# A gated cross-attention and expert kernel: three rotating expert banks, a regrouped step, constant low halves on VectorE

## The edit

The six small transfers of gates, biases and weights and the one of similarity weights become two, packed on the host into `cols` and `rows`. The transpose bank of x and the row-maximum bank share one bank, the gate logits go to the bank of the other transposes, and the bank that becomes free is a third expert bank. In the step, TensorE takes the second half of the projection after slot 0 and the attention product after the transposes; ScalarE, VectorE and GpSimd change their order likewise. The low halves of the constant weights are formed on VectorE. Products of the identity matrix are added at the start, and an early Exp on a single element.

```diff
-        bank_e = bank("bank_e")
+        bank_er = bank("bank_er")
         bank_h = bank("bank_h")
-        bank_r = bank("bank_r")
-        bank_m = [bank("bank_m0"), bank("bank_m1")]
+        bank_m = [bank(f"bank_m{p}") for p in range(3)]
...
@@ tensor
-                    if n >= 2:
-                        before = divmod(n - 2, UNITS)
+                    if n >= 3:
+                        before = divmod(n - 3, UNITS)
...
+            def idle_products(n):
+                for _ in range(n):
+                    pe.matmul(bank_m[2][:, 0:P], ident[:, :], ident[:, :], start=True, stop=True)
             pe.wait_ge(s_ident, 1)
+            idle_products(8)
...
-                    pe.wait_ge(s_f_hi, b + 1)
-                    pe.wait_ge(s_f_lo, b + 1)
-                    (the 6 products of f with wqv)
                 slot(s, 0)
                 if has(s - 2):
                     b = s - 2
+                    pe.wait_ge(s_f_hi, b + 1)
+                    pe.wait_ge(s_f_lo, b + 1)
+                    (the 6 products of f with wqv)
                     pe.wait_ge(s_eT, b + 1)
                     pe.wait_ge(s_wp, b + 1)
...
-                if has(s - 1):
-                    (the 6 products of bank_h)
                 if t >= 0:
                     (transposes of h)
                 if has(s + 1):
...
+                    wait(pe, s_batt, b - 1)
                     (transposes of e, now to bank_er)
+                if s == -1:
+                    idle_products(2)
+                if s == 0:
+                    idle_products(5)
+                if has(s - 1):
+                    (the 6 products of bank_h)
+                if s > B:
+                    slot(s, 1)
                 if t >= 0:
                     pe.wait_ge(s_hT, t + 1)
                     (gate logits, now to bank_t)
+                if s <= B:
+                    slot(s, 1)
...
@@ scalar
-                act.dma_start(wsim_cols[:, :], ...)      (and six more)
+            act.dma_start(cols[:, :], small_cols).then_inc(s_cols, 16)
+            act.dma_start(rows[:, :], small_rows.partition_broadcast(P)).then_inc(s_rows, 16)
+            act.wait_ge(s_zero, 1)
+            act.activation(act_one[:, :], act_zero[:, :], ACT.Exp)
...
-                if has(s):
+                if has(s) and s > 0:                     (in step 0: after the copies eT and qT)
                     act.wait_ge(s_rinv, s + 1)
                     wait(act, s_aT_tr, s)
                     act.activation(a_norm[:, :], a_exp[:, :], ACT.Copy, scale=a_rinv[:, s:s + 1]).then_inc(s_a, 1)
...
-                (hq_hi before the copies hT, eT and qT; f_hi before slot 1)
+                (hq_hi after them; f_hi after slot 1)
...
@@ vector
+                if has(s + 1) and s >= 1:
+                    sum_w1(s + 1)                        (was behind wp)
...
+                if s == 1:
+                    dve.wait_ge(s_wqv_split, 1)
+                    dve.tensor_tensor(wqv_lo[:, :, :], wqv[:, KD:3 * KD, :], wqv_hi[:, :, :].bitcast(F32),
+                                      ALU.subtract).then_inc(s_wqv_split, 1)
                 slot(s, 2)
                 slot(s, 3)
+                for u in wexp_splits.get(s, ()):
+                    dve.wait_ge(s_wexp_hi, u + 1)
+                    dve.tensor_tensor(wexp_lo[:, :, u * UW:(u + 1) * UW], unit_weights(u),
+                                      wexp_hi[:, :, u * UW:(u + 1) * UW].bitcast(F32), ALU.subtract).then_inc(s_wexp_lo, 1)
...
@@ gpsimd
-                if s == 1:
-                    pool.wait_ge(s_wqv_split, 1)
-                    low(wqv_lo[:, :, :], wqv[:, KD:3 * KD, :], wqv_hi[:, :, :], s_wqv_split)
...
-                for u in wexp_splits.get(s, ()):
-                    pool.wait_ge(s_wexp_hi, u + 1)
-                    low(wexp_lo[:, :, u * UW:(u + 1) * UW], unit_weights(u), wexp_hi[:, :, u * UW:(u + 1) * UW], s_wexp_lo)
```

More of the change, by code:

```diff
@@ L100, in gated_cross_attention_moe @@
         ident = sb("ident", [P, P])
[L101 to L104, removed]
+        cols = sb("cols", [P, 3 * KD + KD * E])
+        rows = sb("rows", [P, 3 + 2 * D])
+        wsim_cols = cols[:, 0:3 * KD]
+        wg = cols[:, 3 * KD:3 * KD + KD * E].rearrange("q (k e) -> q k e", k=KD)
+        gates = rows[:, 0:2]
+        bsim = rows[0:L, 2:3]
+        w1_rows = rows[0:L, 3:3 + D]
+        bqv_rows = rows[0:L, 3 + D:3 + 2 * D]
+        act_zero = sb("act_zero", [1, 1])
+        act_one = sb("act_one", [1, 1])
         tg = sb("tg", [P, 2])
-        bqv_rows = sb("bqv_rows", [L, D])
         tgb = sb("tgb", [L, D])
@@ L184, in gated_cross_attention_moe @@
         bank_q = bank("bank_q")
-        bank_e = bank("bank_e")
+        bank_er = bank("bank_er")
         bank_h = bank("bank_h")
-        bank_r = bank("bank_r")
-        bank_m = [bank("bank_m0"), bank("bank_m1")]
-        LG_COL = 128
-        s_small = sem("s_small")
-        s_wsim = sem("s_wsim")
+        bank_m = [bank(f"bank_m{p}") for p in range(3)]
+        MT_COL = KD * L
+        LG_COL = CT * L
+        s_cols = sem("s_cols")
+        s_rows = sem("s_rows")
+        s_zero = sem("s_zero")
         s_wqv = sem("s_wqv")
@@ L292, in load_wexp @@
                                  w_exp[2 * u:2 * u + 2, k * P:(k + 1) * P, :].rearrange("e q n -> q e n")).then_inc(s_wexp[u], 16)
-            rows = out.rearrange("b l d -> (b l) d")
+            out_rows = out.rearrange("b l d -> (b l) d")
             def repack(b):
@@ L312, in store @@
                     sp.wait_ge(s_o, t + 1)
-                sp.dma_start(rows[t * P:(t + 1) * P, :], xt[t % TR][:, :]).then_inc(s_out[t % TR], 16)
+                sp.dma_start(out_rows[t * P:(t + 1) * P, :], xt[t % TR][:, :]).then_inc(s_out[t % TR], 16)
             load_x(0)
@@ L369, in slot @@
                     for k in range(KD):
-                        mm = split_product(bank_m[n % 2][:, :],
+                        mm = split_product(bank_m[n % 3][:, :],
                                            (hT_hi[t % HR][:, k, :], hT_lo[t % HR][:, k, :]),
@@ L391, in _ @@
                     wait(pe, s_hT, sum(1 for f_ in front if f_ < s))
+                    wait(pe, s_idx, sum(1 for f_ in front if f_ < s))
                     for i in range(CT):
@@ L396, in _ @@
                     wait(pe, s_batt, b)
-                    wait(pe, s_idx, sum(1 for f_ in front if f_ < s))
-                    pe.transpose(bank_r[:, 0:L], m[:, b:b + 1].to_broadcast([L, P]), ident[0:L, 0:L]).then_inc(s_mT_tr, 1)
+                    pe.wait_ge(s_qT, min(s + 1, B))
+                    pe.transpose(bank_er[:, MT_COL:MT_COL + L], m[:, b:b + 1].to_broadcast([L, P]), ident[0:L, 0:L]).then_inc(s_mT_tr, 1)
                 if has(s - 2):
@@ L408, in _ @@
                                       (wqv_hi[:, k, :], wqv_lo[:, k, :]), k == 0, False)
+                slot(s, 0)
+                if has(s - 2):
+                    b = s - 2
                     pe.wait_ge(s_f_hi, b + 1)
@@ L443, in _ @@
                     wait(pe, s_qT, b)
+                    wait(pe, s_batt, b - 1)
                     for k in range(KD):
-                        mm = pe.transpose(bank_e[:, k * L:(k + 1) * L], e[b % 3][:, k * P:(k + 1) * P], ident[0:L, 0:L])
+                        mm = pe.transpose(bank_er[:, k * L:(k + 1) * L], e[b % 3][:, k * P:(k + 1) * P], ident[0:L, 0:L])
                     mm.then_inc(s_eT_tr, 1)
-                slot(s, 1)
+                if s == -1:
[3 more added lines that the diff above has]
+                if has(s - 1):
+                    b = s - 1
+                    pe.wait_ge(s_aT, b + 1)
+                    pe.wait_ge(s_c[b % 2], 16 * (b // 2 + 1))
+                    wait(pe, s_hq_lo, b)
+                    for k in range(KD):
+                        for i in range(CT):
+                            mm = pe.matmul(bank_h[:, k * L:(k + 1) * L], c_in[b % 2][:, i, k * P:(k + 1) * P], aT[:, i, :],
+                                           start=i == 0, stop=i == CT - 1)
+                    mm.then_inc(s_av, 1)
+                if s > B:
+                    slot(s, 1)
                 if t >= 0:
                     pe.wait_ge(s_hT, t + 1)
[L450 to L453, removed]
                     for k in range(KD):
-                        mm = pe.matmul(bank_r[:, LG_COL:LG_COL + E], hT[t % 2][:, k, :], wg[:, k, :], start=k == 0, stop=k == KD - 1)
+                        mm = pe.matmul(bank_t[:, LG_COL:LG_COL + E], hT[t % 2][:, k, :], wg[:, k, :], start=k == 0, stop=k == KD - 1)
                     mm.then_inc(s_lg, 1)
+                if s <= B:
+                    slot(s, 1)
                 slot(s, 2)
@@ L471, in slot @@
                     for j in range(2):
-                        ins = act.activation(o_act[t % 2][:, 2 * (u - 1) + j, :], bank_m[n % 2][:, j * D:(j + 1) * D], ACT.Copy,
+                        ins = act.activation(o_act[t % 2][:, 2 * (u - 1) + j, :], bank_m[n % 3][:, j * D:(j + 1) * D], ACT.Copy,
```

(107 more changed lines are left out.)

27 lines of the change are left out of this document (4 added, 23 removed).

## The computation

```python
Sim = (xn @ w1)[:, :, None] + (c @ w2)[:, None, :] + einsum('bid,bjd->bij', xn * w3, c) + b_sim
A = softmax(Sim, axis=2)
hq = einsum('bij,bjd->bid', A, c)
Batt = softmax(max(Sim, axis=2), axis=1)
hc = einsum('bi,bid->bd', Batt, xn)[:, None, :]
x = x + tanh(g_xattn) * (concat([xn, hq, xn * hq, xn * hc]) @ W_qv + b_qv)     # xn = layernorm(x)
top_w, top_idx = top_k(softmax(layernorm(x) @ Wg), 2), divided by their sum
x = x + tanh(g_ffn) * sum_of_two(top_w * (layernorm(x) @ We[top_idx]))
```

## Where the time went without the edit

| | |
|---|---|
| median of 3 runs | 407.58 us (407.02 to 408.63) |
| profiled execution, its span | 406.41 us, 404.6 us |
| TensorE (PE) busy | 364.5 us, 90% |
| VectorE (DVE), ScalarE (ACT), GpSimd (POOL) busy | 299.8, 208.2, 221.5 us |
| granted TensorE clock, mean | 0.996 |
| PE and DVE busy in 0 to 20 us | 7.4 and 5.2 us |
| the same, 20 to 60 us | 30.9 and 32.5 us |
| the same, 60 to 80 us | 16.5 and 15.1 us (granted clock 0.91) |
| the same, 80 to 340 us | 249.9 and 200.9 us |
| the same, 340 to 405 us | 59.9 and 46.1 us |

### One profiled run, no edit

One profiled execution on the slowest core, in us unless ns is written; L12 is line 12 of the kernel. 1 busy time (PEld: TensorE's weight loads), 2 busy tenths in 40 slices (PEclk: granted clock), 3 DMA queues, 4 the chain that ended last, 5 costly groups with the idle time before them and its releaser, 6 DMA issues.

```text
span 404.6 us, 7373 instructions
## 1 busy us (share of the span) xinstructions
PE 364.5 (90%) x2056; PEld 300.9 (74%) x2056; DVE 299.8 (74%) x1087; ACT 208.2 (51%) x597; POOL 221.5 (55%) x284
## 2 busy tenths in 40 slices
PE   2576879798998999999999999898999999999995
PEld 1264668586887888787888888686878878888874
DVE  1377899577785898888867867787775678777666
ACT  3375556364555656555565456454555556534240
POOL 1255444744556465747545564746536664647573
PEclk9999999899999999999999999999999999999999
DMA  6864533242322333332333233332322332200000
GB/s 150 259 193 141 166 96 101 74 121 74 100 96 89 116 98 112 113 112 75 99 108 86 87 100 112 112 113 61 104 86 84 103 101 65 62 27 24 26 26 26
DMA packets 30455, 39.44 MB, mean 97 GB/s; under 512 B 4176, under 2 KB 26416, under 8 KB 30416
## 3 DMA queue, kind: packets, MB, share of 16 engines
q1 hardware_dynamic: 28688, 38.74, 31.8%
q10 hardware_dynamic: 1728, 0.24, 0.4%
HBM read 31.63 MB, written 3.67 MB: 87 GB/s over the span
## 4 chain that ended last, share of the span: by engine, by line
PE 44%; DVE 20%; issue 15%; POOL 12%; ACT 5%; DMA 3%; SPq 0%; DVEq 0%; POOLq 0%; ACTq 0%
PE bank_m L352 21%; PE bank_q L352 6%; PE bank_s L385 6%; DVE wp L694 4%; PE bank_h L429 4%; PE bank_q L420 4%; DVE s_junk L634 3%; DMA x_in<-in_x 3%; POOL o_pair L750 2%; ACT o_act L472 2%; DVE xt L573 2%; POOL rstd L773 2%; PE bank_t L393 1%; DVE f L704 1%; POOL rstd L794 1%
## 5 line engine op out<-in xcount | busy, mean ns | idle before, releaser
L352 PE MATMUL bank_m<-wexp_hi,hT_hi 128*128 128x512 f32 x224 | 94.7, 423 | 13.9 <-DVE xt L573 8.4
L472 ACT ACTIVATE o_act<-bank_m,w 128x256 f32<-128x256 f32 x162 | 67.0, 470 | 56.9 <-PE bank_m L352 56.8
L352 PE MATMUL bank_m<-wexp_lo,hT_hi 128*128 128x512 f32 x224 | 89.0, 397 | 0.0
L352 PE MATMUL bank_m<-wexp_hi,hT_lo 128*128 128x512 f32 x224 | 88.8, 396 | 0.0
L352 PEld LDWEIGHTS bank_m<-wexp_hi,hT_hi 128*128 128x128 f32 x224 | 42.4, 189 | 24.6 <-DVE xt L573 9.9
L385 PE MATMUL bank_s<-cT,qT 128*112 128x375 f32 x128 | 49.3, 509 | 10.2 <-ACT qT L535 10.2
L750 POOL TENSOR_TENSOR o_pair<-o_act 128x512 f32<-128x512 f32 x27 | 35.5, 1315 | 32.2 <-ACT o_act L472 32.2
L429 PEld LDWEIGHTS bank_h<-aT,c_in 125*128 125x128 f32 x384 | 48.0, 192 | 2.7 <-ACT aT L491 0.7
L352 PEld LDWEIGHTS bank_m<-wexp_lo,hT_hi 128*128 128x128 f32 x224 | 42.4, 189 | 10.1
L429 PE MATMUL bank_h<-aT,c_in 125*128 125x112 f32 x384 | 47.9, 274 | 0.3 <-ACT aT L491 0.3
L352 PEld LDWEIGHTS bank_m<-wexp_hi,hT_lo 128*128 128x128 f32 x224 | 42.6, 190 | 6.0
(11 more groups left out here) (88 smaller groups left out, 843.3 us busy)
## 6 DMA issues: line engine op xcount, KB each, us to landing
cT<-in_ctx_t SPq DMA_DIRECT2D x32, 375.0 KB, 3.8
c_in<-in_ctx SPq DMA_DIRECT2D x32, 375.0 KB
x_in<-in_x SPq DMA_DIRECT2D x32, 112.0 KB, 2.3
out_x<-xt SPq DMA_DIRECT2D x28, 128.0 KB, 3.3
wexp<-in_L_ffn_We SPq DMA_DIRECT2D x8, 256.0 KB, 3.7
wqv<-in_L_xattn_W_qv SPq DMA_DIRECT2D x1, 1024.0 KB, 12.2
xt<-x SPq DMA_DIRECT2D x8, 112.0 KB, 2.2
xt<-x SPq DMA_DIRECT2D x8, 96.0 KB, 2.1
```

Of the source, the lines that this page charges most:

```text
L352: mm = pe.matmul(dst, lhs[a], rhs[b], start=first and n == 0, stop=last and n == 2)
L472: ins = act.activation(o_act[t % 2][:, 2 * (u - 1) + j, :], bank_m[n % 2][:, j * D:(j + 1) * D], ACT.Copy, scale=w8[:, t, 2 * u + j:2 * u ...
```

## Expected

Past 60 us TensorE was taken to set the pace, losing time to waits for expert banks. From 407.6 us, 9 (banks), 2 (start) and 1 (low halves) were subtracted: 395.6 us, 387 to 403.5 us in 8 of 10 cases.

## Measured

Run time went down by 5.4%.

The changed kernel takes 385.15 us in the median (384.73 to 385.70), beside 407.3 us for the kernel before on the same chip: a ratio of 0.9462, with a 95% interval of 0.9418 to 0.9506. The profiled execution took 385.70 us, with a span of 383.9 us, 20.7 us under the span of before.

A forecast was written before the change was run, and what follows sets the result against it.

The forecast's parts named there:

- 9 of the 14.0 us of waits on expert banks recovered: TensorE past 60 us: a third expert bank recovers 9 of 14.0 us spent waiting for VectorE (8.4) and ScalarE (5.6).
- 1.4 us of slack: Expert units on TensorE: a third bank gives one unit more, six products 0.23 us apart; most waits no longer than about that.
- The start gives 2 us: Start of the kernel: copies before normalising, an earlier first table load and early products keeping TensorE occupied together gain 2 us.
- the copies ahead of a_norm: ScalarE's start: copying the second batch's projection first ends the delay of the second similarity product, at 16.45 us after 4.53 idle.
- the early products: Start on TensorE: added products keep it occupied; counted within the 2 us, with no size of their own.
- The table load: Start: two small-weight transfers in place of seven bring the first table load forward, for about 0.6 us.
- The low halves: 1.2 us each on VectorE, net zero for it, 1 us gained for the kernel: Constant weights' low halves, moved from GpSimd (2.36 us each): five cost VectorE 6 us, blocking is spared, weights come sooner.
- Some 2 us of blocking in most of the five: VectorE during GpSimd's five low halves: it crawls, and moving them spares it some 2 us in most.
- The way to the other side, 0.5 us of new waits in each step: Shared transpose bank and moved products open waits in 32 steps, beside VectorE's extra work: about 411 us; slower given 0.07.
- The 3 us for everything in the start: Forecast terms outside the expert-bank waits: 2 us for the start and 1 us for the low halves.

## Review

### Why the prediction was wrong

The main cause of the outcome, 22.2 us less (407.3 to 385.15 us), is that TensorE no longer waits for expert banks to be emptied. The third bank put alone into the kernel before brought 13.9 us (392.88 beside 406.75 us). The changed kernel with two expert banks in place of three was still 14.7 us ahead (392.05 us). Two moves alone in the kernel before, of one rounding on ScalarE and of one sum on VectorE, brought 11.4 us (395.10 beside 406.54 us). The forecast was 395.6 us, 387 to 403.5 us: right in direction and in the main mechanism, and too small by almost half.

- *9 of the 14.0 us of waits on expert banks recovered.* This is the step that failed. In the traces the stretches that hold all but 0.7 us of these waits became 19.5 us shorter: 4.4 us in the step with the longest wait, 13.7 us in the 24 steps behind it, 1.4 us in the tail.
  - Nothing of the 14.0 us was left: the trace of after has no wait of TensorE from 60 us on. The prediction gave each wait 1.4 us of slack, one unit's products. By that rule alone about 12 us of the 14.0 us are recovered; the 9 us had no working. The rule was itself too tight for the longest wait, 2.9 us, which the third bank alone removed whole. The unit that waited was the last of its step, and the next one stood behind 3.4 us of other products (78.20 to 81.62 us in the trace of before), so that the late bank was not needed for longer than one unit.
  - The edits to the lists of ScalarE and VectorE were not priced at all, though with two banks and TensorE's order as it was they saved 8.5 us between batches 7 and 31; together with the bank they left TensorE without any wait.
  - The waits cost more than the idle time that the profile lists. Between batches 7 and 31 the kernel before lists 9.8 us of idleness (9.0 of it for expert banks), the changed one none, and the stretch became 13.7 us shorter (271.8 to 258.1 us). Of the difference, about 2.3 us are the two products around each wait, which overlap their neighbours less, and 0.3 us a low clock. The remaining 1.3 us fit the new order of TensorE's products, which no run has alone.
  - Behind the longest wait, 2.91 us, the granted clock stood at 0.50 for 3.4 us, worth another 1.7 us (the 0.3 us above are a part of it). The page of before had shown it, as a granted clock of 0.91 from 60 to 80 us, and the forecast had no term for it.
- *The start gives 2 us*, by the copies ahead of a_norm, an earlier table load and the early products. The whole start, up to the similarity product of batch 6, gave 1.3 us in the two traces, so the size was near, but the start varies by 1 to 2 us from one execution to the next, so that luck may have part in it, and the reasons were not borne out. The second similarity product did start 2.2 us earlier (14.29 for 16.45 us). Undoing the order of copies made it 0.93 us later and left the kernel at 385.01 us. The table load, for which 0.6 us were put in without a row behind them, moved from 4.93 to 1.67 us and was worth nothing in the profiled execution, since the second input landed later and VectorE's statistics of it began at 5.12 us instead of 3.74 us. Without the identity products the kernel took 385.74 us, which the intervals do not tell from 385.15 us. A gain of 1 us or so in the first 20 us is absorbed before TensorE becomes the engine that sets the pace.
- *The low halves: 1.2 us each on VectorE, net zero for it, 1 us gained for the kernel.* The 1.2 us was right (1.21 us), by luck in part: scaling 0.31 us from 224 to 1024 columns gives 1.4 us, and 0.31 us was only the share of f in the chain, f itself taking 0.38 us. Some 2 us of blocking in most of the five also rested on one row (0.42 to 2.48 us); the other showed about 1 us (0.19 to 1.15 us). The gain was not there: with the low halves back on GpSimd the kernel took 384.20 us, and batch 6 started at 60.72 us, against 60.78 us.
- *The way to the other side, 0.5 us of new waits in each step*, did not come. The shared transpose bank does bring new waits, 4.4 us for the row-maximum weights, but all of them in the first 60 us.

TensorE's listed busy time hardly changed, 365.9 against 364.5 us, but 5.8 us of the new figure are identity products; the work itself takes some 4 us less.

In the sum: 9 us was forecast for the waits on expert banks, and the stretches that hold them gave 19.5 us in the traces. The 3 us for everything in the start stand against 1.3 us. The two traces differ by 20.7 us and the medians by 22.2 us; where the other 1.5 us lie the traces cannot say. If they lie in the start, the term for it was nearly right in size.

### What to carry to other kernels

When one engine sets the pace and its waits for emptied buffers are short and scattered, ask two things of each wait: how much work stands before the buffer is needed again, and what stands ahead of the emptying in the other engines' lists. Either cure removes most of the same waits, so their gains must not be added; here 13.9 and 14.7 us made 22.2 us. Price such waits above the idle time that the profile lists (here by 0.26 us each), and look for a fallen clock behind the long ones.

Edits in the start are worth little as long as another chain paces the start: compare the time at which the first step of the steady part begins, not that of the product which was hastened, and compare it over more than one execution, as it varied by 1 to 2 us here.

### What the runs showed of the hardware

- A wait of 2.91 us was followed by a stretch at the granted clock 0.50 (75.4 to 78.8 us) while TensorE was busy; waits of 1.83 us and less after 60 us, in the kernel before and in the kernels with two moves or with two banks, had no such stretch behind them.
- In the start the clock falls several times: the changed kernel shows 0.88 on average from 20 to 60 us. The kernel with ScalarE's old first step shows 1.00 there, with the two spans at 383.9 and 382.5 us, the whole difference ahead of batch 6, and medians that cannot be told apart. That these falls are worth about 1 us to a single execution is an inference from the two traces, not a separate test.
- Expert products of 128 x 512 started 0.23 us apart and were listed with 0.39 us each. At the full granted clock the first behind a wait took 0.50 us, the first behind transposes or gate logits 0.48 us, and one behind another unit 0.40 us; the same first product also took 0.39 to 0.40 us behind products of the projection.
- A low half of 128 x 1024 took 2.33 to 2.38 us on GpSimd (one in the kernel before 2.5 us) and 1.21 us on VectorE, and while one of GpSimd's ran, an instruction of VectorE with 128 x 256 elements stood until it ended (2.13 us, 0.63 us in the mean).
